# Attention pipeline: mask as a matmul, row sums applied behind the product with v, evacuations on ScalarE, second expert bias per tile, a finer order of steps

## The chip, the cores and the metric

The kernel runs on one core of a Trainium2 chip. The metric is the device time of one execution in microseconds (us). TensorE is called PE, VectorE DVE, ScalarE ACT, GpSimd POOL, and the queue that issues most transfers SP.

## What is computed

64 sequences of 64 tokens with 256 features pass four layers. Shapes below are those of the inputs.

```python
# layer 0: one of three MLPs for each sequence, chosen by `condition`, added to x, then a layer norm
# layer 1: adapter; down to 64, gelu, one of 16 matrices for each sequence, up to 256, residual, layer norm
# layer 2 (here `_ln` is a layer norm without gain)
x = _ln(src) * (1.0 + scale) + shift
q, k, v = (x @ Wq + bq), (x @ Wk + bk), (x @ Wv + bv)      # 16 heads of 16
scores = einsum('bhqd,bhkd->bhqk', q / sqrt(16), k) + attention_bias
scores = where(src_mask, -inf, scores)
ctx = einsum('bhqk,bhkd->bhqd', softmax(scores), v)
x = x + (ctx @ Wo + bo)
x = x + _gelu2((_ln(x) * g2 + beta2) @ W1 + b1) @ W2 + b2
# layer 3: layer norm, instance norm over tokens, a gain and shift for each sequence, then 8 experts, top 2
probs = softmax(h_flat @ router_w)
gates, idx = top_k(probs, 2); gates = gates / gates.sum(-1)
hid = relu(einsum('nd,edf->nef', h_flat, exp_w1) + exp_b1)
eout = einsum('nef,efd->ned', hid, exp_w2) + exp_b2
return x + einsum('ned,ne->nd', eout, combine)             # combine: the two gates, else 0
```

## The kernel before

*Three stages.* The first stage (to about 250 us in the trace) is layer 0, in 18 tiles of four sequences sorted by their condition; it writes its result to DRAM (`x1n`). The second is the attention pipeline of layers 1 and 2 and the front of layer 3. The third (from about 1166 us) is the expert stage: 71 tiles of 128 rows, each of one expert.

*The attention pipeline.* Its work unit is a group of 8 sequences (512 tokens), `NG` = 8 groups. The work on a group is cut in four streams. A is the adapter, the second layer norm, q, k and v. B is the attention and its output projection. D is the MLP of layer 2. C is the norm, the router, and the scatter of each token's row to the rows of its two experts (`rows_in`). In round i the engines work on A of group i, B of i-1, D of i-2 and C of i-3 (`LAG`). Round 0 has A alone, 1 has A and B, 2 has A, B and D, 3 to 7 have all (4 to 7 are one loop), 8 has B, D, C, 9 has D and C, 10 has C. `ORDER` (L58) is a list of steps, written out by hand; each engine goes through it in this order and issues what it has in each step, so an instruction waits behind those of earlier steps on its engine. `rounds` (L424) does this.

*PSUM.* Streams A and D share four banks (`banks_a`), B and C the other four (`banks_b`). `FILLS` (L64) names for each step the units it fills, who reads them (ACT or DVE) and in which banks. `Units` (L96) turns this into semaphore counts: `wait_free` makes PE wait until the last reader of the bank is done, `filled` and `read` are what readers and followers wait for. The four transposes of 128x128 of a unit are written by `to_rows` and `from_rows` (L645, L656).

*The steps around the change.* B.s (L727, L1442): 64 small matmuls give scores of four sequences over four banks; DVE adds `bias` (which POOL had added the mask to, `bias_mask` L2026) and takes each row's maximum; POOL subtracts it (L2038). B.e (L1127): ACT takes the exponential. B.m (L1458, L2041): DVE sums the rows and takes the reciprocal; POOL multiplies all probabilities by it (L2045). B.t transposes them to `pT`, B.p (L756, L1137) multiplies them with `vbd`, and ACT copies `ctxT`. B.o, B.r2, D.h3: projection, rows, layer norm, back to columns. A.r1 (L1389): layer norm of layer 1, gain and shift on POOL (L2021, L2023), statistics again, second layer norm (L1396). A.x2 (L1399) makes `xmT` and its high and low part (`thigh`, `tlow`), which q and k use in three f32r matmuls for one. D.h3 does so with `dhigh` and `dlow` (L1481). `normalise` (L1365) does the three layer norms whose input is in PSUM: DVE takes statistics, POOL the power -0.5 (`rstd`, L2002), DVE subtracts and multiplies. A.k and A.v (L1417, L1426) spread k and v to block-diagonal tiles on DVE, with their biases. C.tok and C.hf: instance norm on DVE with a power on POOL, `hfT`. C.ge: gates. C.ct and C.b2 (L1577, L1581): the mixture of gates is transposed and multiplied with the second biases of the experts; DVE adds that to `xres`, which SP then stores to `sums`. C.rk: rank of each token within its expert. C.scat: POOL issues eight indirect transfers.

*The expert stage.* PE does `lay`, `up`, `down` for each tile (L1036 to L1068), ACT the relu, DVE `turn`, `part_hid`, `take` (L1936 to L1963); `take` multiplies the product with the row's gate, POOL's `add` issues the transfer that adds it to `sums`. The plan of tiles is made between the pipeline and this stage (L1900 to L1929), from the last ranks.

## Time and profile before

| | us |
|---|---|
| median of 3 runs | 1668.42 |
| lowest, highest | 1665.39, 1669.65 |
| the profiled execution | 1670.17 |
| span of its instructions | 1668.4 |
| PE busy | 1308.4 (78%) |
| DVE busy | 1007.3 (60%) |
| POOL busy | 674.7 (40%) |
| ACT busy | 540.3 (32%) |

A row of a view names the line of the kernel, the engine, the operation, the tile written and those read. Tiles that are cut from one allocation go by its name: `early` holds `nrow`, `x2row`, `bias`, `kbd`, `vbd`, `ctxT` and others, `late` the MLP's hidden tile, `more` the tiles `x3T`, `n3row`, `h4T`, `hfT`, `n4row`. L1100 is the helper through which ACT's operations are made. Time that an engine idles is given with what released it. PE's durations overlap from one matmul to the next.

### The profile page before, as it was taken

Reading aid. Unit: us, or ns where it says so; the run is one execution under the profiler, and the core shown is the slowest. Engines: PE = TensorE matmul, PEld = TensorE weight load, DVE = VectorE, ACT = ScalarE, POOL = GpSimd, SP = SyncE. Lnnn points to the kernel's source line nnn. Section 1 sums busy time; section 2 is a strip of 40 time slices with the busy share of each in tenths; the row PEclk is TensorE's granted clock in tenths of the full one; section 3 lists DMA queues with packets and bytes.
Section 4 is the critical chain, followed back from the end, with each engine's and each line's share of the span. In section 5 each row is a group of like instructions: output and inputs, shape, how many; then the busy total and the mean of one; then the engine's idle time right before and its main releaser. Section 6 shows DMA issues by size and latency. Waiting matters only on the chain.

```text
span 1668.4 us, 32824 instructions
## 1 busy us (share of the span) xinstructions
PE 1308.4 (78%) x9934; PEld 1093.2 (66%) x9935; DVE 1007.3 (60%) x2297; ACT 540.3 (32%) x1121; POOL 674.7 (40%) x677
## 2 busy tenths in 40 slices
PE   3787852547878878797797868752999999999994
PEld 3787751435555655655565455531999999999994
DVE  6677761556687787878778784546344444444442
ACT  3454530113233151423314232340333333333331
POOL 5476751353434354544434351334122322232231
PEclk9898985768987978888797887775999999999997
DMA  7221114212122022223201200702677777767775
GB/s 184 62 48 41 49 38 76 39 26 39 26 39 39 26 39 41 60 38 63 38 25 25 38 26 13 240 26 71 208 196 205 193 192 197 207 191 193 201 202 143
DMA packets 152200, 158.65 MB, mean 95 GB/s; under 512 B 81226, under 2 KB 131016, under 8 KB 152072
## 3 DMA queue, kind: packets, MB, share of 16 engines
q1 hardware_dynamic: 133176, 132.18, 29.6%
q0 software_dynamic: 13584, 17.78, 6.4%
q10 hardware_dynamic: 5376, 7.87, 1.7%
q8 instruction: 36, 0.59, 0.2%
q14 instruction: 28, 0.23, 0.0%
HBM read 130.06 MB, written 31.92 MB: 97 GB/s over the span
## 4 chain that ended last, share of the span: by engine, by line
PE 54%; DVE 16%; issue 7%; POOL 6%; ACT 2%; DMA 1%; SPq 1%; POOLq 0%; DVEq 0%; ACTq 0%
PE banks_b L1065 12%; PE banks_a L636 8%; PE banks_a L1052 8%; PE banks_b L1052 7%; PE banks_a L799 6%; PE banks_a L719 3%; PE banks_b L739 2%; PE banks_b L815 2%; POOL t_rstd L2051 1%; DVE dlow L1481 1%; POOL rows_in L2058 1%; DVE more L1519 1%; PE banks_b L751 1%; POOL sc L2045 1%; PE banks_a L1040 1%
## 5 line engine op out<-in xcount | busy, mean ns | idle before, releaser
L1065 PE MATMUL banks_b<-w2high,hid_h 128*128 x568 | 166.2, 293 | 0.0
L1940 DVE COPY xsT<-banks_a 128x256 f32<-128x256 f32 x71 | 30.2, 425 | 221.1 <-PE banks_a L1040 221.1
L1065 PE MATMUL banks_b<-w2high,hid_l 128*128 x568 | 160.4, 282 | 0.0
L1065 PE MATMUL banks_b<-w2low,hid_h 128*128 x568 | 160.3, 282 | 0.0
L799 PE MATMUL banks_a<-late,wff 128*128 128x512 f32 x256 | 125.3, 652 | 21.4 <-DVE early L1376 21.4
L1100 ACT ACTIVATE hid<-banks_a,b1c 128x128 f32<-128x128 f32 x288 | 82.4, 369 | 181.5 <-PE banks_a L1052 181.5
L1052 PE MATMUL banks_a<-xsT,w1slot 128*128 128x128 f32 x1152 | 136.3, 277 | 3.8 <-DMA w1slot<-L_cond_exp_w 3.8
L2038 POOL TENSOR_TENSOR sc<-sc,smx 128x1024 f32<-128x1024 f32 x32 | 63.3, 1998 | 182.4 <-DVE smx L1454 182.4
L1052 PEld LDWEIGHTS banks_a<-xsT,w1slot 128*128 128x128 f32 x1152 | 133.6, 194 | 4.2 <-issue 4.2
L2160 POOL DMA_INDIRECT sums<-ys,idxc x71 | 111.1, 1564 | 56.2 <-POOL idxc L2157 51.5
L1052 PE MATMUL banks_b<-xsT,w1slot 128*128 128x128 f32 x1120 | 130.8, 275 | 0.0
L1100 ACT ACTIVATE hid<-banks_b,b1c 128x128 f32<-128x128 f32 x280 | 80.2, 369 | 150.0 <-PE banks_b L1052 150.0
L1052 PEld LDWEIGHTS banks_b<-xsT,w1slot 128*128 128x128 f32 x1120 | 128.2, 192 | 0.0
L2157 POOL CAST idxc<-sc 128x1 uint32 (+1 forms) x71 | 13.3, 187 | 275.9 <-DVE ys L1962 273.6
L1100 ACT ACTIVATE late<-banks_a,colv 128x512 f32<-128x512 f32 x80 | 56.4, 706 | 185.2 <-PE banks_a L636 97.2
L799 PEld LDWEIGHTS banks_a<-late,wff 128*128 128x128 f32 x256 | 53.1, 211 | 88.0 <-issue 75.6
L1065 PEld LDWEIGHTS banks_b<-w2low,hid_h 128*128 128x128 f32 x568 | 108.5, 191 | 0.0
L1065 PEld LDWEIGHTS banks_b<-w2high,hid_h 128*128 128x128 f32 x568 | 108.3, 191 | 0.0
L1065 PEld LDWEIGHTS banks_b<-w2high,hid_l 128*128 128x128 f32 x568 | 108.3, 191 | 0.0
L1954 DVE TENSOR_TENSOR hid_l<-hid,hid_h 128x512 fp32r<-128x512 f32 x142 | 91.4, 685 | 0.0
L1100 ACT ACT_TABLE_LOAD x62 | 79.5, 1283 | 17.9 <-PE banks_a L948 12.3
L2058 POOL DMA_INDIRECT rows_in<-hrow,idx x64 | 67.5, 1054 | 32.6 <-issue 18.0
(371 smaller groups left out, 3234.4 us busy)
## 6 DMA issues: line engine op xcount, KB each, us to landing
w1slot<-L_cond_exp_w SPq DMA_DIRECT2D x71, 1024.0 KB, 5.6
early<-fside_Bx16xSxS SPq DMA_DIRECT2D x64, 256.0 KB, 6.0
xs<-rows_in SPq DMA_DIRECT2D x71, 129.0 KB, 4.8
w2raw<-L_cond_exp_w SPq DMA_DIRECT2D x8, 1024.0 KB, 13.2
r_ins<-x SPq DMA_DIRECT2D x72, 64.0 KB, 2.1
early<-x1n SPq DMA_DIRECT2D x8, 512.0 KB, 4.6
sums<-xres SPq DMA_DIRECT2D x8, 512.0 KB, 3.6
x1n<-xmT ACTq DMA_DIRECT2D x36, 64.0 KB, 2.0
```

Of the source, the lines that this page charges most:

```text
L636: last = mm(o, a, b, start=(k == 0), stop=(k == len(pairs) - 1))
L719: last = mm(o, xmT[:, k, b * S:(b + 2) * S], wv[:, k, :], start=(k == 0), stop=(k == 1))
L739: last = mm(PB[b * S:(b + 1) * S, r, pr * D + c * P:pr * D + (c + 1) * P], qT[rows, c, g * S:(g + 1) * S], kbd[rows, c, g, :, :].rearrange ...
L799: last = mm(ua.bank(f"g{c}"), wf2[:, k, ck(c)], fT[:, k, :], start=(k == 0), stop=(k == FC - 1))
L815: last = mm(ub.bank("lg")[:, n * NE:(n + 1) * NE], hfT[:, k, n * P:(n + 1) * P], wrt[:, k, :], start=(k == 0), stop=(k == 1))
L1052: last = mm(bank8(2 + 2 * k + h)[:, ck(f % 4)], w1slot[k][:, c, ck(f)], xsT[:, k, ck(c)], start=(c == 0), stop=(c == 1))
L1065: last = mm(bank8(6 + k)[:, 0:D], h[:, k, f, :], w[:, bass.ds(e * FC + f, 1), :].rearrange("p a n -> p (a n)"), start=(f + n == 0), stop=( ...
L1100: return nc.scalar.activation(out, src, func, **kw)
L1954: tt(hid_l[:, k, at, :], hid[:, k, at, :], hid_h[:, k, at, :].bitcast(F32), ALU.subtract)\
L2038: g.tensor_tensor(sc[:, pr, :, :], sc[:, pr, :, :], wide, ALU.subtract)\
L2058: g.indirect_dma_start(out=rows_in, out_offset=bass.IndirectOffsetOnAxis(ap=idx[:, n, k:k + 1], axis=0), in_=hrow[:, n, k, :], in_offset=N ...
L2160: g.indirect_dma_start(out=sums, out_offset=bass.IndirectOffsetOnAxis(ap=idxc[:, k:k + 1], axis=0), in_=ys[:, k, :], in_offset=None, compu ...
```

## The change

- The mask is not added to `bias` by POOL. In B.s, PE first writes it to the four banks by a matmul with a bf16 identity (`identb`), and the scores accumulate on top.
- POOL does not scale the probabilities. ACT spreads the reciprocal row sums over each head's 16 columns (`rwide`, B.m), PE transposes that (unit `rb`), ACT copies it (`rspread`), and DVE multiplies the product with v by it on the way to `ctxT` (B.p).
- The three layer norms of `normalise` are written by ACT, as scale and shift; POOL makes the shift `nm` by one more small multiplication. DVE keeps the statistics. The copy to `xres` goes to ACT too.
- ACT evacuates k and v. The bias of k becomes a column for each half (`bkh`); that of v is multiplied with Wo once and joins that of the projection (`bo4`).
- C.ct and C.b2 are gone. In `take`, DVE adds the expert's second bias (`b2rows`, loaded once after the last D) ahead of the gate.
- A.r1 is split in A.r1, A.n1, A.s2, A.n2; B.r2 and D.r3 get B.n3 and D.n4. `ORDER` is another one; `READ_AT` tells `Units` that a bank is read in a later step.

```diff
-ORDER = ["B.s0", "D.h3", "C.h4", "A.x1", "C.tok", "B.e0", "B.m0", "D.f1a", "D.f1b", "B.bias", "A.dn", "C.hf",
-         "B.t0", "A.ex", "C.lg", "B.s1", "C.ge", "A.up", "D.f1c", "B.e1", "C.ct", "B.p0", "B.m1", "C.b2", "A.r1",
-         "D.f1d", "C.rk", "D.f2a", "D.f2b", "A.bias", "B.t1", "D.r3", "B.p1", "C.hr", "B.o", "A.x2", "B.r2",
-         "A.q", "A.k", "C.scat", "A.v0", "A.v1"]
+ORDER = ["A.x1", "D.h3", "A.dn", "B.s0", "D.f1a", "C.h4", "A.ex", "B.e0", "D.f1b", "C.tok", "D.f1c", "B.m0",
+         "A.up", "B.t0", "A.r1", "B.s1", "C.hf", "D.f1d", "A.n1", "A.s2", "B.p0", "D.f2a", "B.e1", "B.m1",
+         "A.n2", "C.lg", "D.f2b", "B.t1", "D.r3", "B.p1", "C.ge", "D.n4", "B.o", "A.x2", "C.hr", "B.r2", "C.rk",
+         "A.q", "B.n3", "A.k", "A.v0", "A.v1", "C.scat"]
...
-         "A.up": [("u0", "dve", 2), ("u1", "dve", 3)], "A.r1": [("r10", "dve", 0), ("r11", "dve", 1)],
+         "A.up": [("u0", "dve", 2), ("u1", "dve", 3)], "A.r1": [("r10", "act", 0), ("r11", "act", 1)],
...
-         "A.k": [("k0", "dve", 2), ("k1", "dve", 3)], "A.v0": [("v0", "dve", 0), ("v1", "dve", 1)],
-         "A.v1": [("v2", "dve", 2), ("v3", "dve", 3)],
-         "B.o": [("o0", "dve", 1), ("o1", "dve", 2)], "B.r2": [("r20", "dve", 3), ("r21", "dve", 0)],
+         "A.k": [("k0", "act", 2), ("k1", "act", 3)], "A.v0": [("v0", "act", 0), ("v1", "act", 1)],
+         "A.v1": [("v2", "act", 2), ("v3", "act", 3)],
...
-    FILLS[f"B.p{duo}"] = [(f"cx{duo}", "act", 0)]
+    FILLS[f"B.p{duo}"] = [(f"rb{duo}", "act", 1), (f"cx{duo}", "dve", 0)]
+READ_AT = {"A.r1": "A.n1", "B.r2": "B.n3", "D.r3": "D.n4"}
...
+        rspread = cut(6, 512, [1, GT])
+        rwide = cut(7, 512, [2, D])
...
-                sp.wait_ge(*ub.read(i + 2, "b21"))
+                sp.wait_ge(sem("xres_ready"), i + 1)
...
+            sp.wait_ge(*ua.filled(NG + 1, "r31"))
+            sp.dma_start(b2rows[:, :, :], t["L3_cond_exp_b2"].partition_broadcast(P)).then_inc(sem("b2_loaded"), 16)
...
+                m = mneg[:, part(i, TT, 2 * duo, 2), :].unsqueeze(2).broadcast_to([P, 2, 4, S])
+                for r in range(4):
+                    mm(PB[:, r, :], identb[:, :], m, start=True, stop=False)
...
-                                          kbd[rows, c, g, :, :].rearrange("p j s -> p (j s)"), start=True, stop=True)
+                                          kbd[rows, c, g, :, :].rearrange("p j s -> p (j s)"), start=False,
+                                          stop=(pr + c == 2))
...
-                        pe.wait_ge(sem("probs_ready"), half(i, duo, k // 2))
+                        pe.wait_ge(sem("exped"), half(i, duo, k // 2))
...
+                pe.wait_ge(sem("rsum_wide"), 2 * i + (duo + 1))
+                ub.wait_free(pe, i, f"rb{duo}")
+                for pr in range(2):
+                    for c in range(DC):
+                        last = nc.tensor.transpose(ub.bank(f"rb{duo}")[:, c * D + pr * P:c * D + (pr + 1) * P],
+                                                   rwide[:, pr, ck(c)], ident[:, :])
+                ub.fill(last)
...
-            def c_ct(i):
-                pe.wait_ge(sem("cmix_ready"), i + 1)
-                ub.wait_free(pe, i + 2, "ct")
-                for n in range(TT):
-                    last = nc.tensor.transpose(ub.bank("ct")[0:NE, n * P:(n + 1) * P], cmix[:, n, :], ident[:, :])
-                ub.fill(last)
-            def c_b2(i):
-                pe.wait_ge(*ub.read(i + 2, "ct"))
-                for k in range(2):
-                    ub.wait_free(pe, i + 2, f"b2{k}")
-                    for h in range(2):
-                        n = 2 * k + h
-                        last = mm(ub.bank(f"b2{k}")[:, h * D:(h + 1) * D], ctT[:, n * P:(n + 1) * P], b2e[:, :],
-                                  start=True, stop=True)
-                    ub.fill(last)
...
+            def normalise(i, u, units, s, tag, out, lag=0):
+                act.wait_ge(sem(f"{tag}_rstd"), 2 * i + 2)
+                for n in range(TT):
+                    src = u.bank(units[n // 2])[:, (n % 2) * D:(n % 2 + 1) * D]
+                    last = acts(out[:, n, :], src, ACT.Identity, bias=nm[s][:, n:n + 1], scale=rs[s][:, n:n + 1])
+                    if n % 2:
+                        u.done(last, units[n // 2])
+            def a_n1(i):
+                normalise(i, ua, ["r10", "r11"], "A", "l1", nrow)
+            def b_n3(i):
+                normalise(i, ub, ["r20", "r21"], "B", "l3", n3row)
+            def d_n4(i):
+                act.wait_ge(*ua.filled(i + 2, "r31"))
+                if not (isinstance(i, int) and i == 0):
+                    act.wait_ge(sem("x_stored"), 16 * i)
+                act.wait_ge(sem("l4_rstd"), 2 * i + 2)
+                for k in range(2):
+                    last = acts(xres[:, 2 * k:2 * k + 2, :], ua.bank(f"r3{k}").rearrange("p (a d) -> p a d", a=2), ACT.Copy)
+                last.then_inc(sem("xres_ready"), 1)
+                normalise(i, ua, ["r30", "r31"], "D", "l4", n4row)
...
+            def a_k(i):
+                for c in range(2):
+                    act.wait_ge(*ua.filled(i, f"k{c}"))
+                    src = by_seq(ua.bank(f"k{c}"))
+                    for j in range(2):
+                        last = acts(kbd[:, c, :, j, :], src, ACT.Identity, bias=bkh[:, c, j:j + 1], scale=head_half[:, j:j + 1])
+                    ua.done(last, f"k{c}")
+            def a_v(i, units):
+                if isinstance(i, int) and i == 0 and units[0] == 0:
+                    act.wait_ge(sem("vbd_cleared"), 1)
+                for n in units:
+                    act.wait_ge(*ua.filled(i, f"v{n}"))
+                    for j in range(2):
+                        rows = slice(j * S, (j + 1) * S)
+                        src = ua.bank(f"v{n}")[rows, :].rearrange("p (b a j d) -> p b a j d", b=2, j=2, d=HD)[:, :, :, j, :]
+                        b0, b1 = (b + j for b in v_seqs(n))
+                        if b1 < GB:
+                            last = acts(vbd[rows, b0:b1 + 1:2, :, j * HD:(j + 1) * HD], src, ACT.Copy)
+                        else:
+                            for h, b in enumerate((b0, 0)):
+                                last = acts(vbd[rows, b, :, j * HD:(j + 1) * HD], src[:, h], ACT.Copy)
+                    ua.done(last, f"v{n}")
...
+            def b_m(i, duo):
+                act.wait_ge(sem("rsum_ready"), half(i, duo, 1))
+                if not (isinstance(i, int) and i == 0 and duo == 0):
+                    act.wait_ge(*ub.filled(i if duo else i - 1, f"rb{1 - duo}"))
+                acts(rwide[:, :, :].rearrange("p a (h d) -> p a h d", d=HD),
+                     rsum[:, :, :].unsqueeze(3).broadcast_to([P, 2, H, HD]), ACT.Copy).then_inc(sem("rsum_wide"), 1)
...
-                act.wait_ge(*ub.filled(i, f"cx{duo}"))
-                ub.done(acts(ctxT[:, :, duo * D:(duo + 1) * D], ub.bank(f"cx{duo}").rearrange("p (c n) -> p c n", c=2),
-                             ACT.Copy), f"cx{duo}")
+                act.wait_ge(*ub.filled(i, f"rb{duo}"))
+                ub.done(acts(rspread[:, 0, :], ub.bank(f"rb{duo}"), ACT.Copy), f"rb{duo}")
...
+                if tag != "l2":
+                    ts(nm[s][:, :], mv[s][:, :, 0], -1.0, None, ALU.mult)
...
-            def normalise(i, u, units, s, tag, out, eps, before=None, lag=0):
-                srcs = [u.bank(units[n // 2])[:, (n % 2) * D:(n % 2 + 1) * D] for n in range(TT)]
+            def halves(u, units):
+                return [u.bank(units[n // 2])[:, (n % 2) * D:(n % 2 + 1) * D] for n in range(TT)]
+            def stats_of(i, u, units, s, tag, eps, lag=0):
 
                 def wait(n):
                     if n % 2 == 0:
                         v.wait_ge(*u.filled(i + lag if lag else i, units[n // 2]))
-                stats(i, s, srcs, tag, eps, wait)
-                if before:
-                    before()
-                v.wait_ge(sem(f"{tag}_rstd"), i + 1)
-                for n in range(TT):
-                    last = ts(out[:, n, :], srcs[n], mv[s][:, n, 0:1], rs[s][:, n:n + 1], ALU.subtract, ALU.mult)
-                    if n % 2:
-                        u.done(last, units[n // 2])
+                stats(i, s, halves(u, units), tag, eps, wait)
...
-                v.wait_ge(sem("bias_masked"), 2 * i + (duo + 1))
+                wait_apart(v, sem(f"bias_loaded{duo}"), 64 * i + 64)
...
+            def b_p(i, duo):
+                wait_apart(v, *ub.read(i, f"rb{duo}"))
+                v.wait_ge(*ub.filled(i, f"cx{duo}"))
+                ub.done(tt(ctxT[:, :, duo * D:(duo + 1) * D], ub.bank(f"cx{duo}").rearrange("p (c n) -> p c n", c=2),
+                           rspread[:, 0, :].rearrange("p (c n) -> p c n", c=2), ALU.mult), f"cx{duo}")
...
-                def keep():
-                    if not (isinstance(i, int) and i == 0):
-                        wait_apart(v, sem("x_stored"), 16 * i)
-                    for k in range(2):
-                        last = cp(xres[:, 2 * k:2 * k + 2, :], ua.bank(f"r3{k}").rearrange("p (a d) -> p a d", a=2))
-                    last.then_inc(sem("xres_ready"), 1)
-                normalise(i, ua, ["r30", "r31"], "D", "l4", n4row, EPS, keep, 2)
+                stats_of(i, ua, ["r30", "r31"], "D", "l4", EPS, 2)
...
-                for k, a in enumerate((gp, gd)):
-                    last = tt(cm[:, k, :, :], oh[:, k, :, :], a[:, :].unsqueeze(2).broadcast_to([P, TT, NE]), ALU.mult)
-                after(last, "gate_step", 5 * i + 5)
-                tt(cmix[:, :, :], cm[:, 0, :, :], cm[:, 1, :, :], ALU.add).then_inc(sem("cmix_ready"), 1)
...
+                else:
+                    v.wait_ge(sem("b2_loaded"), 16)
+                e = v.value_load(meta[0:1, 0, part(t_, 1)], min_val=0, max_val=NE - 1)
+                after(tt(ys[:, k, :], bank8(6 + k)[:, 0:D], b2rows[:, bass.ds(e, 1), :].rearrange("p a n -> p (a n)"), ALU.add),
+                      "y_biased", t_ + 1)
                 v.wait_ge(sem("info_kept"), t_ + 1)
-                ts(ys[:, k, :], bank8(6 + k)[:, 0:D], info[:, part(t_, 1), 1:2].rearrange("p a b -> p (a b)"), None, ALU.mult)\
+                ts(ys[:, k, :], ys[:, k, :], info[:, part(t_, 1), 1:2].rearrange("p a b -> p (a b)"), None, ALU.mult)\
                     .then_inc(sem("y_copied"), 1)
...
+                if tag != "l2":
+                    wait_apart(g, sem(f"{tag}_rstd"), 2 * i + 1)
+                    g.tensor_tensor(nm[s][:, :], nm[s][:, :], rs[s][:, :], ALU.mult).then_inc(sem(f"{tag}_rstd"), 1)
...
-            def bias_mask(i, duo):
-                wait_apart(g, sem(f"bias_loaded{duo}"), 64 * i + 64)
-                for pr in range(2):
-                    m = mneg[:, part(i, TT, 2 * duo + pr, 1), :]
-                    last = g.tensor_tensor(bias[:, duo, pr, :, :], bias[:, duo, pr, :, :], m.broadcast_to([P, H, S]), ALU.add)
-                last.then_inc(sem("bias_masked"), 1)
...
-            def b_m(i, duo):
-                for pr in range(2):
-                    g.wait_ge(sem("rsum_ready"), half(i, duo, pr))
-                    wide = rsum[:, pr, :].unsqueeze(2).broadcast_to([P, H, S])
-                    g.tensor_tensor(sc[:, pr, :, :], sc[:, pr, :, :], wide, ALU.mult)\
-                        .then_inc(sem("probs_ready"), 1)
```

## Rows read from the trace of the kernel before

**Rows 1.** Busy time by stretch: length, busy by engine, clock, DMA share, GB/s
```profile
320.60:398.80 78.20, 43.38 (x414) 30.91 (x414) 46.57 (x86) 15.06 (x18) 32.74 (x25) 0.76 0.21 34
398.80:483.70 84.90, 68.76 (x510) 45.99 (x509) 56.76 (x105) 25.70 (x32) 34.59 (x26) 0.88 0.19 32
483.70:580.90 97.20, 80.28 (x567) 55.09 (x566) 77.21 (x173) 31.73 (x41) 45.40 (x35) 0.84 0.23 44
...
876.40:975.50 99.10, 81.20 (x568) 55.89 (x569) 76.79 (x173) 31.72 (x41) 45.39 (x35) 0.83 0.20 37
975.50:1055.20 79.70, 56.39 (x395) 38.77 (x393) 54.24 (x122) 27.42 (x35) 26.14 (x15) 0.81 0.09 29
1055.20:1107.50 52.30, 43.43 (x155) 29.33 (x155) 20.18 (x87) 14.47 (x21) 11.69 (x11) 0.79 0.49 161
1107.50:1166.50 59.00, 12.69 (x58) 9.85 (x58) 37.11 (x95) 19.50 (x16) 33.33 (x20) 0.50 0.18 63
...
1180.00:1640.00 460.00, 460.00 (x4009) 460.00 (x4008) 203.55 (x484) 158.45 (x555) 135.77 (x206) 1.00 0.72 196
```

**Rows 2.** Timeline of PE, round of 677 to 776: start, us, operation [idle before]
```profile
686.80 0.73 PE L636 MATMUL banks_a<-dhigh,whigh 128*128 128x512 f32 x2 [4.08 <-DVE dlow L1481]
...
689.64 1.05 PE L636 MATMUL banks_a<-dlow,whigh 128*128 128x512 f32 x2
690.50 0.91 PE L636 MATMUL banks_a<-dhigh,wlow 128*128 128x512 f32 x2
...
692.63 0.62 PE L636 MATMUL banks_a<-dhigh,whigh 128*128 128x512 f32 x2
...
703.45 3.58 PE L815 MATMUL banks_b<-wrt,more 128*128 128x8 f32 x16 [4.45 <-DVE more L1522]
...
717.79 0.91 PE L636 MATMUL banks_a<-dhigh,wlow 128*128 128x512 f32 x2
...
730.27 16.57 PE L799 MATMUL banks_a<-late,wff 128*128 128x512 f32 x32 [3.58 <-DVE early L1376]
...
760.57 1.22 PE L636 MATMUL banks_a<-thigh,whigh 128*128 128x512 f32 x2 [3.56 <-DVE tlow L1414]
...
765.85 0.79 PE L636 MATMUL banks_a<-thigh,whigh 128*128 128x512 f32 x2
```

**Rows 3.** Groups by shape, same round: count, busy us, mean ns, idle before
```profile
L2031 POOL TENSOR_TENSOR early<-early,mspace 128x1024 f32<-128x1024 f32 x4 | 8.5, 2132 | 0.0
L2045 POOL TENSOR_TENSOR sc<-sc,rsum 128x1024 f32<-128x1024 f32 x4 | 7.5, 1898 | 6.4 <-DVE rsum L1463 6.4
L1396 DVE TENSOR_SCALAR early<-early,mv_A,rs_A 128x256 f32<-128x256 f32 x4 | 5.0, 1307 | 1.1 <-POOL rs_A L2004 1.1
L1519 DVE TENSOR_TENSOR more<-more,t_mul 128x512 f32<-128x512 f32 x2 | 3.3, 1674 | 0.0
L1376 DVE TENSOR_SCALAR more<-banks_a,mv_D,rs_D 128x256 f32<-128x256 f32 x4 | 1.9, 539 | 0.0
L1515 DVE TENSOR_TENSOR t_mul<-t_rstd,sty 128x16 f32<-128x16 f32 x1 | 1.8, 1765 | 0.2 <-POOL t_rstd L2051 0.2
L1522 DVE TENSOR_TENSOR more<-more,t_add 128x512 f32<-128x512 f32 x2 | 1.3, 689 | 0.1
```

**Rows 4.** The page's groups, whole span: count, busy us, mean ns, idle before
```profile
L1100 ACT ACTIVATE hid<-banks_a,b1c 128x128 f32<-128x128 f32 x288 | 82.4, 369 | 181.5 <-PE banks_a L1052 181.5
...
L1100 ACT ACTIVATE late<-banks_a,colv 128x512 f32<-128x512 f32 x80 | 56.4, 706 | 185.2 <-PE banks_a L636 97.2
```

**Rows 5.** Timelines of POOL and PE in the last round, with C alone
```profile
1116.79 2.93 POOL L2051 TENSOR_TENSOR t_rstd<-t_var,mhalf 128x16 f32<-128x16 f32 x1
...
1138.27 1.01 PE L838 MATMUL banks_b<-ident,cmix 128*8 128x128 f32 x4 [11.75 <-DVE cmix L1558]
1140.15 3.74 PE L847 MATMUL banks_b<-b2e,ctT 8*128 8x256 f32 x8 [0.86 <-DVE ctT L1579]
```

**Rows 6.** Timeline of DVE in one expert tile, behind `take`
```profile
1201.49 0.42 DVE L1940 COPY xsT<-banks_a 128x256 f32<-128x256 f32 x1 [2.94 <-PE banks_a L1040]
```

134 lines of the change are left out of this document (59 added, 75 removed), and 3 rows, old and new, of tables (FILLS, VECS).

## The prediction

> **What bounds the kernel now.** I read the busy table by stretch first, cut at the starts of B.s0 on VectorE (DVE), so that one stretch is one round of the attention pipeline [rows 1]. Five full rounds take 97.2 to 99.1 us each, 491.8 us together, and in none is an engine full: TensorE (PE) is busy 80 to 81 us, DVE 77, GpSimd (POOL) 45, ScalarE (ACT) 32, at a granted clock of 0.83 to 0.84. The expert stage behind them is different: PE is busy for all of its 460 us at clock 1.00, so nothing that leaves PE's matmuls there alone can speed it up.
>
> Then the timeline of PE in one full round [rows 2]. There are four long stalls, 4.08, 4.45, 3.58 and 3.56 us, each released by DVE: `dlow` of D.h3, `hfT` of C.hf, the normalisation of A.r1, `tlow` of A.x2. With short ones they are 18 us. The first, second and fourth are followed by matmuls at half rate: a line of two f32r matmuls lasts 1.05 us there and 0.62 us later. Slow, they start 0.43 us apart (689.64 to 690.50, for two); fast, it must be 0.43 / 2 less for each, 0.22. The slow stretches run from 686.8 to 691.4, from 703.5 to 718.7 and from 760.6 to 765.9, 25 us together. At full rate the same work would take half to 0.55 of that, about 14 us. So 11 us of the 81 are the price of the low clock, 1.2 instead of 2.4 GHz, and the round's work at full clock is 70 us.
>
> Last the groups by shape of that round [rows 3], for why DVE is late. The same fp32 work costs it far more beside a POOL operation: 1307 ns for 128x256 (L1396, under the mask addition) against 539 (L1376, even from PSUM), 1674 for 128x512 (L1519) against 689 (L1522), 1765 for 16 columns (L1515).
>
> **Part by part, one full round.**
> *POOL* loses four mask additions (8.5 us) and four scalings (7.5); it gains three multiplications of 128x4. No row has those: they cost between nothing and the power of 128x16, 2.9 us [rows 5]; a quarter of the columns and a simpler operation, so I take 0.3. POOL falls from 45 to 30 us.
> *DVE* loses three normalisations (four of 539 ns each, pipelined 1.9), and, priced by L1522's 0.69 for 128x512, four evacuations of k (2.8), eight half-size ones of v (3), two copies to `xres`, one to `ctT`, two additions of the second bias (3.4 for the five): 15 us. It gains two products with the spread row sums (0.7 each) and three negations. That is 14 us less, and freed from the mask addition L1396 costs 1.9 at most, 3 us less: DVE goes from 77 to about 60.
> Here the Trainium skill, SBUF — State Buffer, section on the ports, bears on it: VectorE operations with two SBUF inputs, or in a two-port mode, and GpSimd operations exclude each other for a whole instruction. Rows L1519 and L1396 agree. By that page C.hf is not freed at all but must wait for what POOL has running; the walk below goes by that, too, from rows L1519 and L1515.
> *ACT* gains 12 normalisations of 128x256, 4 evacuations of k, 9 of v, 2 of `xres`, 2 wide copies; the two copies of `cx` come back on `rb`. For 128x256 the bounds are 0.37 (128x128) and 0.71 us (128x512) [rows 4]; I take 0.45, a third of the way as its columns are. 21 x 0.45 + 4 x 0.7 + 4 x 0.7 = 15 us. In the new order Exp and the two Gelus change places five times a round instead of seven; these two loads I leave out. ACT ends at 47 us, not the bound.
> Against the move speaks the Trainium skill, VectorE: DVE Perf Modes, section on the TRN2 errata: each ScalarE instruction pays a fixed cost, so pieces should be large. By its table the 128x256 piece from PSUM is an estimated 0.36 us; 12 of them would be 4.3 us instead of my 5.4.
> *PE* loses `ct` and `b2`: 1.01 + 3.74 us at the low clock of the tail [rows 5], half of it at the full one, 2.4, and up to 0.9 of waiting. It gains 8 mask matmuls of 512 columns and 8 transposes. A bf16 matmul of this size isn't in the trace: bounds are an f32r one at full and at low clock, 0.22 and 0.43 us [rows 2]; I take 0.22, since no long stall stands before B.s0 now, 1.8 us, and 1.0 for the transposes, priced as eight quarter-size fp32 ones at half a slow `ct` transpose each. Net +0.4.
>
> *What is late next.* I walk the new ORDER with these durations. A.x1 must wait 1 us for v3's evacuation. D.h3 is followed by A.dn and B.s0, 4 us of PE work, which covers ACT's four outputs and `dlow`: the 4.08 goes. f1a, h4, ex, f1b, f1c, up, t0, r1, s1, f1d and p0 follow with waits of about 1 us, to 30 us. C.hf now stands behind s1, with POOL centring and then scaling x2: by L1515 and L1519 it takes 9 us and ends at about 39, while PE is in f2a until 38: 1 us of the 4.45 stays. A.n1 to A.n2 lie beside f2a, so the 3.58 goes. Then lg and f2b, to 51; t1, r3, p1, a wait of 1.5 for the product on DVE, o, to 60; x2, hr, r2 with 1.7 for ACT's `hrow` copies. `tlow` still takes DVE 4 us behind x2, with hr and r2 beside it: 1 us stays, 2 in doubt. Waits are about 8 us. Of the slow-clock price I keep 4: fewer long stalls, but q and k follow one. 70 + 0.4 + 8 + 4 = 82, and 2 us for handovers between engines that the walk leaves out (loop rounds in the trace are 1.5 longer than unrolled ones): 84 us. Five rounds save 5 x 14.4 = 72.
>
> *Other rounds* [rows 1]. Head: group 0 alone runs A only; L1396 shrinks by 3 us, the rest is as long: -3. The first round with B (78.2 us) is a chain, PE busy 43: I get 74, -4. The second (84.9, no C) loses two of its stalls: -9. The round without A (79.7): five waits and `b2` go, -13. The last D (52.3): `ct`, `b2` -4, but `xres` copies now stand ahead of ACT's normalisation, +2: -2. In the last C (59.0), the power of C.tok waits on POOL for eight scatters until 1116.79 [rows 5]. They start behind ACT's `hrow` copies, which now wait for D.n4: two copies to `xres` (1.4), four normalisations (1.8), less what already lay there: +3 to +5, +4. In return `ct` and `b2` between 1138.27 and the ranks at 1144.54 go: -6. Together -33.
>
> *Expert stage* [rows 6]. Each tile's product gets one more pass over 128x256 and an index read on DVE: by the 539 and 689 ns of rows 3 0.5 to 0.7 us; the read no row shows, 0 to 1 (below nothing neither can go: both are added on the same engine). Behind the product DVE idles 2.94 us, from 1198.55 to 1201.49, until PE has transposed the next tile. So 71 tiles cost nothing; without that cover it would be 71 x 1 us. Only the last tiles show it: +1. The load of `b2rows` (1 MB) has the time from the last D to the first product. Its broadcast needs no PE.
>
> **Sum.** The profiled execution took 1670.2 us, its span 1668.4; the median of the runs is 1668.4, 1.8 lower. -72 - 33 + 1 = -104: span 1564, execution 1566, median about 1565.
>
> **Rivals.**
> *A. The stalls go, the clock doesn't.* The short waits at x1, hf, o, hr and x2 keep the granted clock where it is, and ACT's in-order queue (p1, ge, n4, hr, q, n3, k, v) adds some at the round's end, where it frees banks for PE. For it: the slow stretch of 15 us began behind one stall of 4.45. Against: three of four long ones have cover. Then a round is 70 + 0.4 + 11 + 8 + 2 = 91, saving 7 x 5 = 35, with 2 to 4 more where the queue on ACT adds: 20 in the worst; the other rounds keep two thirds of their 33: 1668 - 35 - 22 + 1 = 1612, or 1627 at worst. 25%.
> *B. Slower: the array spends most of a round at the low clock.* One mechanism: PE waits a little at every step, since the finer steps hand over between ACT, DVE and POOL more often. With the share f of the work slow, a round is 8 + 70 x (1 + 0.85 f). It is slower than now from f = 0.35 in the full rounds, and the whole kernel, which has 33 us from elsewhere, from 98.4 + 6.4 us, f = 0.45; today f is 0.18. At f = 0.6 a round is 114, the kernel 1668 + 78 - 33 = 1713; at 0.5, 1685. For it: f1 and q stand right behind stalls. Against: PE's busy share rises. 7%.
> *C. It does not unload what it says.* POOL's additions and scalings might have been hidden anyway, so that only `ct`, `b2` and the tail count: rounds 97, the kernel at 1668 - 7 - 20 = 1641; if the added waits eat that too, no change. Against it: the mask addition alone lengthens L1396 by 3 us, ahead of x2. 7%, 4 of them for no change.
> *D. Better.* If the low clock's price vanished, a round would be 78 to 80: 1540. 4%.
>
> **Chances and range.** Forecast, 1540 to 1590: 57%. A 25, B 7, C 7, D 4. The range of 8 in 10 is 1535 to 1622: it holds the forecast, half of D and most of A, some 79%. The unknown costs lie inside: mask matmuls at 0.43 give 8 x 0.21 = 1.7 a round, 8 in all; ACT at 0.71 gives 21 x 0.26 = 5.5 a round beside PE's work, at worst 27. Faster by over 0.3% (what a measurement of this kernel can tell from no change): 0.89; within: 0.04; slower: 0.07.
>
> **What would show it.** Round length at B.s0: 84. PE idle for hf and A.r1 under 1.5 us each, dlow near 0; the tlow stall at 1 to 3. Granted clock 0.9 or more in the full rounds. L1396's successor under 500 ns each. POOL about 30 us, DVE 60, ACT 47 a round. No `b2` gap before the plan; expert tiles unchanged at 6.66 us. The forecast is wrong if ACT's evacuation of banks, rather than PE, ends the round, or if C.hf ends after 41 us of the round.

## The result and the profile after

The changed kernel takes 1515.5 us (median of 4 runs, 1510.6 to 1518.8); the kernel before, timed beside it, takes 1669.0. The ratio is 0.908, with a 95% interval of 0.905 to 0.911. The forecast of 1565 had the sign right and the size wrong: 153.5 us went, not 104, and the time lies below the range of 1535 to 1622. The profiled execution's span is 1512.6 us.

Busy time by stretch of the changed kernel, cut at the starts of B.s0 on DVE as in [rows 1]. B.s0 now stands behind A.x1, D.h3 and A.dn, so a cut lies some 5 us of PE's work later; the lengths of rounds compare as they are, but the head now takes in A.x1 and A.dn of the next group, and the round without A leaves out a D.h3. Columns: length, then busy time of PE, weight loads, DVE, ACT and POOL, then the granted clock, the DMA share and GB/s.

```profile
317.60:386.70 69.10, 45.53 (x437) 32.55 (x435) 34.85 (x71) 26.00 (x44) 17.42 (x19) 0.83 0.17 39
386.70:459.00 72.30, 66.04 (x525) 44.33 (x525) 38.43 (x83) 38.89 (x62) 18.66 (x21) 0.98 0.16 37
459.00:537.40 78.40, 72.05 (x571) 49.04 (x571) 54.44 (x144) 42.19 (x69) 29.50 (x30) 0.96 0.21 55
...
616.50:695.50 79.00, 72.10 (x571) 49.39 (x571) 54.28 (x145) 42.44 (x69) 29.40 (x30) 0.96 0.20 53
...
852.90:911.00 58.10, 46.93 (x394) 32.30 (x394) 37.62 (x109) 26.99 (x42) 15.39 (x12) 0.92 0.19 64
911.00:944.50 33.50, 29.92 (x106) 19.10 (x104) 10.78 (x51) 11.95 (x17) 8.19 (x7) 0.89 0.53 189
944.50:1009.30 64.80, 10.31 (x76) 9.08 (x77) 41.69 (x114) 22.73 (x25) 33.94 (x23) 0.54 0.25 76
1022.00:1482.00 460.00, 460.00 (x4005) 460.00 (x4004) 224.28 (x553) 157.87 (x554) 140.47 (x205) 1.00 0.65 196
```

The reader is to see three things. A full round is 79 us (77.0 to 80.4), of which PE is busy 72 at a clock of 0.96 in the first three; before, it was 98 with 81 busy at 0.83. The second stretch is short in the same way. And the expert stage is as full of PE as it was.

Against the boundaries of before, with the starts of B.s0 at 317.55, 386.68, 458.97 and 852.87 us and the end of the last f2b at 943.7:

| stretch | before, us | after, us | difference | forecast |
|---|---|---|---|---|
| head, to the first B.s0 | 320.6 | 317.6 | -3 | -3 |
| first round with B | 78.2 | 69.1 | -9 | -4 |
| second round | 84.9 | 72.3 | -13 | -9 |
| five full rounds | 491.8 | 393.9 | -98 | -72 |
| round without A and last D, to the end of f2b | 125.4 | 90.8 | -35 | -15 |
| last C, to the first expert product | 71.3 | 70.6 | -1 | -2 |
| expert stage and end | 496.2 | 498.4 | +2 | +1 |

The waits of PE in one full round of the changed kernel, the counterpart of [rows 2]: all stalls over 0.3 us. Columns: start, us, operation, in brackets the idle time before it and its releaser.

```profile
648.69 3.58 PE L836 MATMUL banks_b<-wrt,more 128*128 128x8 f32 x16 [2.75 <-DVE more L1562]
666.15 3.70 PE L644 MATMUL banks_b<-early,wat 128*128 128x512 f32 x8 [1.12 <-DVE early L1508]
673.60 1.06 PE L660 MATMUL banks_b<-ident,more 128*128 128x128 f32 x8 [1.81 <-ACT hrow L1110]
675.33 0.73 PE L644 MATMUL banks_a<-thigh,whigh 128*128 128x512 f32 x2 [0.34 <-DVE tlow L1479]
675.90 0.62 PE L644 MATMUL banks_a<-tlow,whigh 128*128 128x512 f32 x2
...
689.07 0.66 PE L669 MATMUL banks_a<-ident,early 128*128 128x128 f32 x4 [0.35 <-ACT early L1110]
```

The stalls for dlow and for the normalisation are gone, tlow's is down from 3.56 to 0.34, and the line of q behind it lasts 0.62 us where it was 1.05: it runs at the high clock at once. This holds for the first three full rounds. In the fourth the same three waits (1.12, 1.81, 0.34) end in slow lines, and from the first matmul of q to the first of v it is 7.19 us instead of 5.58; in the fifth the transposes ahead of q are slow (1.91 us at 833.00 for 1.06 here):

```profile
754.08 0.85 PE L644 MATMUL banks_a<-thigh,whigh 128*128 128x512 f32 x2 [0.34 <-DVE tlow L1479]
754.73 1.06 PE L644 MATMUL banks_a<-tlow,whigh 128*128 128x512 f32 x2
```

So the length of the last wait alone doesn't say whether the clock falls.

DVE's timeline of C.hf in that round, the counterpart of L1515 and L1519 in [rows 3]:

```profile
638.74 0.97 DVE L1555 TENSOR_TENSOR t_mul<-t_rstd,sty 128x16 f32<-128x16 f32 x1
639.82 1.75 DVE L1556 SCALAR_TENSOR_TENSOR t_mm<-t_sum,t_mul 128x16 f32<-128x16 f32 x1
641.79 2.10 DVE L1557 TENSOR_TENSOR t_add<-sty,t_mm 128x16 f32<-128x16 f32 x1 [0.22 <-DVE t_mm L1556]
643.81 3.43 DVE L1559 TENSOR_TENSOR more<-more,t_mul 128x512 f32<-128x512 f32 x2
647.34 1.29 DVE L1562 TENSOR_TENSOR more<-more,t_add 128x512 f32<-128x512 f32 x2
```

It takes 9.9 us and ends at 648.6, 32 us behind B.s0 and some 39 behind A.x1 (which starts 7.4 us ahead of B.s0, 688.07 to 695.5): the walk's 9 and 39 us were right. But PE is through with f2a at 645.9, 37 us behind A.x1 where the walk had 38, and so waits 2.75 us and not 1.

### The profile page after: what moved, and what is told of

It is laid out like the page before. It is cut to its first block, busy times and chain, and to the rows that moved or that the text cites. A ratio compares the mean times of both kernels' runs of the same rounds, so it can differ in the third digit from the quotient of the medians.

```text
span 1512.6 us, 33342 instructions
## 1 busy us (share of the span) xinstructions
PE 1244.1 (82%) x9974; PEld 1047.6 (69%) x9975; DVE 853.0 (56%) x2148; ACT 626.3 (41%) x1338; POOL 551.4 (36%) x638
## 4 chain that ended last, share of the span: by engine, by line
PE 62%; DVE 11%; POOL 4%; issue 4%; ACT 3%; DMA 1%; SPq 1%; POOLq 0%; DVEq 0%; ACTq 0%
PE banks_b L1075 13%; PE banks_a L644 11%; PE banks_a L1062 9%; PE banks_b L1062 8%; PE banks_a L820 5%; PE banks_a L727 3%; PE banks_b L644 2%; PE banks_b L765 2%; PE banks_b L836 2%; PE banks_b L752 1%; DVE more L1559 1%; ACT early L1110 1%; POOL rows_in L2083 1%; PE banks_a L1050 1%; PE banks_b L744 1%
## 5 line engine op out<-in xcount | busy, mean ns | idle before, releaser
L2182 POOL DMA_INDIRECT sums<-ys,idxc x71 | 117.1, 1649 | 56.0 <-POOL idxc L2179 51.3
L2070 POOL TENSOR_TENSOR sc<-sc,smx 128x1024 f32<-128x1024 f32 x32 | 60.2, 1901 | 131.8 <-DVE smx L1494 131.8
L1995 DVE TENSOR_TENSOR ys<-banks_b,b2rows 128x256 f32<-128x256 f32 x71 | 30.2, 425 | 82.9 <-issue 43.5
```

The source lines that it names most:

```text
L2070: g.tensor_tensor(sc[:, pr, :, :], sc[:, pr, :, :], wide, ALU.subtract)\
L2182: g.indirect_dma_start(out=sums, out_offset=bass.IndirectOffsetOnAxis(ap=idxc[:, k:k + 1], axis=0), in_=ys[:, k, :], in_offset=None, compu ...
```

## The experiments

"Load" below means which engine does the mask, the scaling, the normalisations, k and v; "cut" means that n1, s2, n2, n3 and n4 stand apart from their statistics in the order. Ratios are against the kernel before, with 95% intervals.

### Order and load, each alone

`old_order`: the changed kernel's work in the order of before.

```diff
-ORDER = ["A.x1", "D.h3", "A.dn", "B.s0", "D.f1a", "C.h4", "A.ex", "B.e0", "D.f1b", "C.tok", "D.f1c", ...
+ORDER = ["B.s0", "D.h3", "C.h4", "A.x1", "C.tok", "B.e0", "B.m0", "D.f1a", "D.f1b", "A.dn", "C.hf",
+         "B.t0", "A.ex", "C.lg", "B.s1", "C.ge", "A.up", "D.f1c", "B.e1", "B.p0", "B.m1", "A.r1", "A.n1",
+         "A.s2", "A.n2", "D.f1d", "C.rk", "D.f2a", "D.f2b", "B.t1", "D.r3", "D.n4", "B.p1", "C.hr", "B.o",
+         "A.x2", "B.r2", "B.n3", "A.q", "A.k", "C.scat", "A.v0", "A.v1"]
```

> The changed kernel with every edit of its steps kept, but the steps in the order of the kernel before (the new steps n1, s2, n2, n3 and n4 right behind the step that they were cut from; bias, ct and b2 gone). Theory U, the unloading of POOL and DVE bought the time and the order only little: 1515 to 1550 us, a full round at most 83, granted clock 0.9 or more. Theory O, the new order bought it (PE work stands ahead of dlow, C.hf lies elsewhere): 1600 us or more, a round of 90 or more with stalls over 3.5 us for dlow and hf again and the clock near 0.85. I hold neither in full: D.h3 to f1a has only C.h4 and x1 between it again, so the stall for dlow comes back with 2 to 4 us, and I expect 1565, a round of 86.

Measured: 1700.8 us, ratio 1.020 (1.018 to 1.022), 34 us slower than the kernel before, which took 1666.8 beside it.

`before_new_order`: the kernel before in the new order, `C.ge`, `C.ct` and `C.b2` ahead of `D.r3`; PE's wait for `wsel` in A.ex also stands behind two other waits.

```diff
-ORDER = ["B.s0", "D.h3", "C.h4", "A.x1", "C.tok", "B.e0", "B.m0", "D.f1a", "D.f1b", "B.bias", "A.dn", "C.hf", ...
+ORDER = ["A.x1", "D.h3", "A.dn", "B.s0", "D.f1a", "C.h4", "A.ex", "B.e0", "D.f1b", "C.tok", "B.bias", "D.f1c",
+         "B.m0", "A.up", "B.t0", "A.r1", "B.s1", "C.hf", "D.f1d", "B.p0", "D.f2a", "B.e1", "B.m1", "C.lg",
+         "D.f2b", "A.bias", "C.ge", "C.ct", "B.t1", "C.b2", "D.r3", "B.p1", "B.o", "A.x2", "C.hr", "B.r2",
+         "C.rk", "A.q", "A.k", "A.v0", "A.v1", "C.scat"]
```

> The kernel before with its steps in the new order as far as its waits let it (its own bias, ct and b2 steps kept; ct and b2 ahead of D.r3). Nothing is taken from POOL or DVE. Theory U: 1645 us or more, a round of 95 or more. Theory O: 1590 us or less, a round of 87 or less. The sum of both parts alone should be near the whole if they don't need each other; if each alone brings little, the two were needed together. I expect 1630: the mask additions still hold DVE's two-input operations, and the normalisation of r1 still stands between stats and x2 on DVE, so PE waits 3 to 4 us there.

Measured: 1702.6 us, ratio 1.021 (1.019 to 1.023), 36 us slower. The first run lies in Theory O's range and this one in Theory U's, so neither order nor load brings the gain alone, and neither theory foresaw a loss. The thought that parts add up fell too: 34 us worse and 36 us worse, with the cut steps, make 153 us better together.

PE's timeline in a round of `old_order` (first three lines) and DVE's of `before_new_order` with PE's longest wait (last two) show what is late:

```profile
701.90 1.21 PE L644 MATMUL banks_a<-dhigh,whigh 128*128 128x512 f32 x2 [4.07 <-DVE dlow L1527]
...
742.94 17.00 PE L820 MATMUL banks_a<-late,wff 128*128 128x512 f32 x32 [5.17 <-ACT late L1110]
...
770.21 6.72 PE L644 MATMUL banks_b<-early,wat 128*128 128x512 f32 x8 [5.15 <-DVE early L1508]
```

```profile
728.63 1.41 DVE L1358 BATCH_NORM_STATS2 st_A<-early 128x6 f32<-128x256 f32 x4 [4.87 <-POOL early L2023]
...
735.62 1.94 PE L768 MATMUL banks_b<-pT,early 128*32 128x64 f32 x64 [12.38 <-DVE sc L1448]
```

The loads are light in `old_order` (DVE 53 us of a round of 106), but engines wait inside their queues: f2 waits 5.17 us for a Gelu that stands behind ACT's wait for nm_A, and in the other kernel DVE waits 4.87 us for POOL's x2 with the score sums of B.s1 queued behind.

### The cut steps

`merged`: the changed kernel with the five steps back beside their statistics; `merged_r1`: only those of r1.

```diff
-         "A.up", "B.t0", "A.r1", "B.s1", "C.hf", "D.f1d", "A.n1", "A.s2", "B.p0", "D.f2a", "B.e1", "B.m1",
-         "A.n2", "C.lg", "D.f2b", "B.t1", "D.r3", "B.p1", "C.ge", "D.n4", "B.o", "A.x2", "C.hr", "B.r2", "C.rk",
+         "A.up", "B.t0", "A.r1", "A.n1", "A.s2", "A.n2", "B.s1", "C.hf", "D.f1d", "B.p0", "D.f2a", "B.e1", "B.m1",
+         "C.lg", "D.f2b", "B.t1", "D.r3", "B.p1", "C.ge", "D.n4", "B.o", "A.x2", "C.hr", "B.r2", "C.rk",
```

(`merged` also has "D.n4" behind "D.r3" and "B.n3" behind "B.r2".)

> The changed kernel in its new order, but with n1, s2 and n2 right behind A.r1, n4 behind D.r3 and n3 behind B.r2, that is with the waits for POOL and ACT as near to the statistics as in the kernel before. The load of each engine is as in the changed kernel. Theory S (in both kernels that came out at 1700 us, DVE or ACT stands in its queue and waits for the chain of r1, 5 us for POOL's x2 alone, with score sums, Gelus or hf queued behind it; cutting r1 in steps with other work between them is what the new order needs): at least 5 us a round, 1560 to 1620. Rival L, the lighter load of POOL and DVE is enough: 1515 to 1535. I expect 1580.

Measured: 1625.3 us, ratio 0.975 (0.972 to 0.978), 110 us more than the changed kernel: Theory S, a little beyond its range.

> The changed kernel with only n1, s2 and n2 put right behind A.r1, and n3 and n4 left where the change puts them. The kernel with all five moved took 1625 us, 110 more than the changed one, and its trace has two long waits of PE in a round, 11.97 us for the score sums of B.s1 at B.p0 and 6.18 for the product of cx at B.o. Theory R: both come from the chain of r1 and of r3 one each, so this one costs the 12 us wait less what it had before, 8 rounds x 8 to 10 = 65 to 80, 1580 to 1595. Rival: r1's chain carries it all, 1615 to 1630, or n4 does, under 1540. I expect 1590.

Measured: 1565.2 us, ratio 0.939 (0.938 to 0.941): +50. The other 60 come with n3 and n4, more than the split that I expected. Part of the 12 us wait is paid back: C.hf now falls into it, and PE's 2.75 us for hf and the slow lines behind them are gone (busy 70.3 us at 0.94). DVE's timeline of `merged_r1`, and PE's line that waits for it:

```profile
586.62 1.41 DVE L1423 BATCH_NORM_STATS2 st_A<-early 128x6 f32<-128x256 f32 x4 [8.27 <-POOL early L2064]
...
589.92 1.38 DVE L1461 TENSOR_SCALAR early<-early,mv_A,rs_A 128x256 f32<-128x256 f32 x4 [1.13 <-POOL rs_A L2040]
591.22 2.35 DVE L1488 TENSOR_TENSOR sc<-banks_b,early 128x1024 f32<-128x1024 f32 x2
...
593.71 1.09 PE L775 MATMUL banks_b<-ident,early 128*128 128x128 f32 x4 [11.97 <-DVE sc L1488]
```

DVE stands idle for 8.27 us, the whole chain from the row statistics over ACT's normalisation to POOL's x2, while the score sums behind it could have run. PE's wait of 11.97 us follows from it, and no engine is any fuller. In `merged` ACT stands in the same way for nm_D (3.55 us, at 730.25) with the copy of rb queued behind, and B.o waits 6.17 us at 734.57.

`spread`: the kernel of `old_order` with A.r1 earlier, n1 and s2 behind D.f1d, n2 between f2a and f2b, n4 and n3 later.

> The old order of the changed kernel's steps (1700.8 us) with the chain of r1 spread: A.r1 four steps earlier, n1 and s2 behind D.f1d, n2 between f2a and f2b, n4 and n3 one or two steps later. Theory S: most of the stalls of 5.17 (Gelus behind n1) and 3.5 go, 1580 to 1630. Rival O', the places of D.h3, B.s0 and C.hf matter more: 1670 or more. I expect 1620.

Measured: 1636.0 us, ratio 0.982 (0.979 to 0.985). Spreading alone brings 65 us in the old order, a little less than Theory S had, but not by the stalls that it named: f2 still waits 4.59 us (5.17 before) and the transposes of r1 4.98 (3.53), while the 5.15 for the product of cx is gone. The other 120 us are the rest of the order.

### The moved work

`mask_pool` (the edit, with the step that does it placed behind C.tok and D.f2b):

```diff
-                m = mneg[:, part(i, TT, 2 * duo, 2), :].unsqueeze(2).broadcast_to([P, 2, 4, S])
-                for r in range(4):
-                    mm(PB[:, r, :], identb[:, :], m, start=True, stop=False)
+            def bias_mask(i, duo):
+                ...
+                    last = g.tensor_tensor(bias[:, duo, pr, :, :], bias[:, duo, pr, :, :], m.broadcast_to([P, H, S]), ALU.add)
```

> The changed kernel with the mask added by POOL again (four additions of about 2.1 us a round, none of them awaited at once) and without the mask matmuls on PE. POOL goes from 29 to 38 us a round, PE loses 1.5 us. Theory U (POOL's operations hold DVE's two-input ones, and that reaches PE): 2 to 6 us a round more, 1530 to 1560 us. Rival, the mask addition was hidden and only PE's added work counts: a round 1 to 2 us shorter, 1500 to 1512. I expect 1535.

Measured: 1514.7 us, ratio 0.909 (0.907 to 0.910). POOL is at 38 us a round instead of 29, and the time stays. In the new order the mask addition was hidden: of the change, this part brings nothing that can be told, and costs nothing. Within the profiled execution the five full rounds are 389.2 us instead of 393.9, as the rival had it (PE is busy 70.4 us in one), and the head and the first two rounds 4.7 us longer; why these are longer no run shows.

`scale_pool`:

```diff
-                        pe.wait_ge(sem("exped"), half(i, duo, k // 2))
+                        pe.wait_ge(sem("probs_ready"), half(i, duo, k // 2))
-    FILLS[f"B.p{duo}"] = [(f"rb{duo}", "act", 1), (f"cx{duo}", "dve", 0)]
+    FILLS[f"B.p{duo}"] = [(f"cx{duo}", "act", 0)]
```

> The changed kernel with the probabilities scaled by POOL between Exp and the transposes again, cx copied by ACT, and without the spread row sums (8 transposes on PE, four wide copies on ACT, two products on DVE less). POOL goes from 29 to 37 us a round, and the chain from Exp to the transposes gets two scalings of 1.9 us. Theory U: 2 to 6 us a round more, 1530 to 1560. Rival, the scalings lay beside PE's f1 and f2 work and cost nothing: 1505 to 1518, since PE has 1.2 us a round less. I expect 1540.

Measured: 1530.9 us, ratio 0.918 (0.917 to 0.920): +15. The scaling lies on the chain from Exp to the transposes, and PE waits for `sc` from POOL, 1.47 and 0.84 us a round.

`norm_dve` (FILLS of r1, r2, r3 say "dve"; DVE's n1, n3, n4 do what ACT's did) and `kv_dve` (FILLS of k, v say "dve"):

```diff
+                    last = ts(out[:, n, :], src, mv[s][:, n, 0:1], rs[s][:, n:n + 1], ALU.subtract, ALU.mult)
-                    last = acts(out[:, n, :], src, ACT.Identity, bias=nm[s][:, n:n + 1], scale=rs[s][:, n:n + 1])
```

> The changed kernel with the three normalisations of 128x256 (12 operations a round) and the two copies to xres done by DVE again, at the places of n1, n3 and n4 in the order. DVE gets 7 to 8 us a round more and ACT 9 less. Theory D (it is DVE's in-order queue that made PE wait in the kernel before, and this is a main part of its load): 3 to 8 us a round, 1540 to 1580. Rival, DVE has 24 us of slack in a round of 79, so it costs under 2 us a round: 1510 to 1530. I expect 1540.

Measured: 1541.4 us, ratio 0.923 (0.921 to 0.925): +26. It is not DVE's load (57 us of a round of 84.9) but its queue: n1 stands behind C.hf there, and PE waits for the bank that it reads. So 26 us is the price at this place in the order, which was made for ACT; no run tries another. The line of PE in a round of `norm_dve`:

```profile
657.47 10.13 PE L820 MATMUL banks_a<-late,wff 128*128 128x512 f32 x16 [6.93 <-DVE early L1458]
```

> The changed kernel with k and v evacuated by DVE again (13 operations a round, some 6 us), at the end of the round. Theory D: DVE works off k and v when it should already take the first score sum and dlow of the next round, so PE waits at the start of the round: 3 to 8 us a round, 1540 to 1580. Rival, A.x1, D.h3 and A.dn on PE cover it: 1510 to 1525. I expect 1530.

Measured: 1512.9 us, ratio 0.907 (0.905 to 0.909): no difference from the changed kernel that can be told. The move of k and v to ACT is worth nothing here.

`all_back`: the four edits above together.

> The changed kernel in its new order and with its finer steps, but with the work where the kernel before had it: mask added by POOL, probabilities scaled by POOL, normalisations, xres, k and v done by DVE. What stays of the change is the order, the cut steps, and the second bias in the expert tiles. Theory S (order and cut steps carry the gain; the engines' loads of 45 and 77 us had room in a round of 80): the sum of the single runs, 1515 - 1 + 15 + 26 - 3 = 1552, within 15 us. Rival U (the loads only matter together, when DVE comes near 75 us of an 80 us round): 1580 to 1620. I expect 1565.

Measured: 1617.5 us, ratio 0.970 (0.969 to 0.972). The single prices sum to 1552, so 65 us come only when the loads act together (DVE 67.7, POOL 45.0 in a round of 95.5), as Rival U had it. PE waits 5.51 us for POOL's scaling where `scale_pool` has 1.47 and 0.84, and 7.71 for n1. PE's lines in that round:

```profile
683.35 3.90 PE L760 MATMUL banks_b<-ident,sc 128*128 128x128 f32 x16 [5.51 <-POOL sc L2105]
...
701.81 8.84 PE L808 MATMUL banks_a<-late,wff 128*128 128x512 f32 x16 [7.71 <-DVE early L1439]
```

The table of what was run, in us (the load of `all_back` is that of before but for ct, b2 and the second bias; the order of `before_new_order` is new as far as its steps allow):

| load | order | steps | time |
|---|---|---|---|
| old | old | not cut (before) | 1668 |
| new | old | not cut (`old_order`) | 1701 |
| old | new | not cut (`before_new_order`) | 1703 |
| new | new | not cut (`merged`) | 1625 |
| new | old | cut (`spread`) | 1636 |
| old | new | cut (`all_back`) | 1617 |
| new | new | cut (after) | 1515 |

### The price of a stall

`stall2` and `stall5` lengthen the path to q by two or five more computations of the second half of tlow:

```diff
+                for n in range(2):
+                    after(last, "again", 2 * i + (n + 1))
+                    last = tt(tlow[:, 1, :], xmT[:, 1, :], thigh[:, 1, :].bitcast(F32), ALU.subtract)
```

> The changed kernel with the second half of tlow computed two times more, 0.69 us and a little each, 1.4 to 1.6 us ahead of q, k and v in each of eight rounds; PE has been idle there for 0.34 us, so it comes to a stall of about 1.9 us. Theory K, a stall this short leaves the granted clock alone: the time grows by what is added, 8 x 1.5 = 12, 1527 us, and q's first matmuls stay at 0.62 us a line of two. Rival, each stall costs clock in proportion: 8 x 3 = 24, 1540.

Measured: 1531.3 us, ratio 0.917 (0.915 to 0.919).

> The same with five repetitions, 3.5 to 3.9 us a round, a stall of about 4.1 us, as long as those of the kernel before. Theory K, a stall of 3.5 us and more brings the matmuls behind it to 1.2 GHz (1.05 us a line of two), for 5 to 11 us of the round: 8 x (3.7 + 3 to 5) = 54 to 70, 1570 to 1585. Rival, the low clock of the kernel before had to do with its busy share as a whole and one stall a round does not bring it back: 8 x 3.7 = 30, 1545. I expect 1575.

Measured: 1551.4 us, ratio 0.930 (0.928 to 0.932). PE's timeline of `stall2`, then of `stall5`:

```profile
686.46 1.22 PE L644 MATMUL banks_a<-thigh,whigh 128*128 128x512 f32 x2 [1.93 <-DVE tlow L1482]
687.47 1.05 PE L644 MATMUL banks_a<-tlow,whigh 128*128 128x512 f32 x2
...
689.78 0.63 PE L644 MATMUL banks_a<-tlow,whigh 128*128 128x512 f32 x2
...
693.44 6.21 PE L727 MATMUL banks_a<-wat,xmT 128*128 128x256 f32 x28
```

```profile
701.12 1.22 PE L644 MATMUL banks_a<-thigh,whigh 128*128 128x512 f32 x2 [3.68 <-DVE tlow L1482]
...
708.93 6.20 PE L727 MATMUL banks_a<-wat,xmT 128*128 128x256 f32 x28
```

From the first matmul of q to the first of v it is 5.58 us in the changed kernel (675.33 to 680.91), 6.98 in `stall2` and 7.81 in `stall5`. So the slow start costs 1.40 us behind a stall of 1.93 and 2.23 behind one of 3.68. A full round of `stall2` is 82.1 us (604.36 to 686.46), 3.0 more for 1.6 us of added stall; one of `stall5` 85.2, 6.2 more for 3.3. My claim that a short stall leaves the clock alone fell; what stands is that in these rounds the added stall costs nearly twice its length. The whole kernel shows less than eight times that (16 and 36 us): the first full round grows by 1.3 us in `stall2` and the last two by 1.5 and 1.9, and in the last two the changed kernel has slow lines at q or just ahead of it already.

### The tail

The last C of the changed kernel, in the timelines of POOL and of DVE:

```profile
965.82 2.93 POOL L2076 TENSOR_TENSOR t_rstd<-t_var,mhalf 128x16 f32<-128x16 f32 x1
968.73 8.94 POOL L2162 TENSOR_TENSOR w2low<-w2raw,w2high 128x2048 fp32r<-128x2048 f32 x2
```

```profile
968.78 8.93 DVE L1555 TENSOR_TENSOR t_mul<-t_rstd,sty 128x16 f32<-128x16 f32 x1 [8.89 <-POOL t_rstd L2076]
```

POOL's subtraction for w2low starts as soon as the power is done, and DVE's 16 columns last as long as it. Before, it started at 1122.90, behind DVE's C.hf, since w2high came late. But it did its harm there too, a step further on: a cast of C.lg, 0.17 us elsewhere, ends with POOL's subtraction at 1133.9. POOL's line and then DVE's, before:

```profile
1122.90 11.00 POOL L2140 TENSOR_TENSOR w2low<-w2raw,w2high 128x2048 fp32r<-128x2048 f32 x2 [3.18 <-ACT w2high L1100]
```

```profile
1129.51 4.42 DVE L1536 CAST mif<-mi 128x8 f32<-128x8 uint32 x1
```

`tail_a`: DVE computes these two parts of w2low as well, behind the plan.

```diff
-            rounds(steps, NG + 2, "C", {"C.tok": low2})
+            rounds(steps, NG + 2, "C")
-            for e in range(3, NE - 2):
+            for e in range(3, NE):
```

> The changed kernel with the two parts of w2low that POOL computed in the last round given to DVE, behind the plan. In the trace of the changed kernel DVE's t_mul of C.hf lasts 8.93 us, from 968.78 to 977.71, and POOL's subtraction for w2low 8.94 us, from 968.73 to 977.67. Theory P (the two exclude each other, so that the last C.hf waited for POOL): t_mul lasts 0.2 us, lg starts 8.8 us earlier, 1506 to 1508. DVE's two further parts, 4.6 us, fit into the 6.3 us in which it is idle before the first tile. Rival, the plan or the scatters end last and take the gain back: 1512 to 1516. I expect 1507.

Measured: 1505.8 us, ratio 0.903 (0.901 to 0.905). DVE's timeline has

```profile
968.56 0.18 DVE L1554 TENSOR_TENSOR t_mul<-t_rstd,sty 128x16 f32<-128x16 f32 x1 [8.90 <-POOL t_rstd L2075]
```

8.75 us less, and it reaches the end.

`tail_b`: the power of the last C.tok ahead of the scatters of the group before.

```diff
+            rounds({s: f for s, f in steps.items() if s != "C.scat"}, NG + 1, "DC")
+            c_tok(NG - 1)
+            c_scat(NG - 2)
+            c_scat(NG - 1)
```

> The same, and POOL's power for the last C.tok moved ahead of the scatters of the group before. The trace of the changed kernel has t_var ready at 957.7 and the power start at 965.82, behind eight scatters. Theory: 8 us more, 1498 to 1501. Rival: the scatters of the group before now stand ahead of DVE's reuse of hrow in the last C.ge and hold it up, so that 2 to 8 us of it come back: 1501 to 1507. I expect 1499.

Measured: 1502.4 us, ratio 0.901 (0.899 to 0.903): 3.4 of the 8 us, in the rival's range and by its cause. The power itself lasts 4.88 us beside DVE's w2low, 2 more than in `tail_a`, and DVE waits 3.18 us in the last C.ge, until the scatters of the group before have read hrow. POOL's and DVE's lines:

```profile
956.83 4.88 POOL L2075 TENSOR_TENSOR t_rstd<-t_var,mhalf 128x16 f32<-128x16 f32 x1 [8.79 <-DVE t_var L1549]
```

```profile
976.51 0.17 DVE L1591 COPY hrow<-tok 128x4 f32<-128x4 f32 x1 [3.18 <-DMA rows_in<-hrow,idx]
```

### C.hf, and the best version

`best1`: `tail_b` with k and v on DVE.

> The kernel with both repairs of the tail (1502.4 us) and k and v evacuated by DVE (2.6 us less on the changed kernel, inside the intervals). If the two add, 1500; if the gain of the second was scatter of the runs, 1502 to 1503.

Measured: 1501.6 us, ratio 0.901 (0.899 to 0.902), as `tail_b`.

`hf_early`:

```diff
-         "A.up", "B.t0", "A.r1", "B.s1", "C.hf", "D.f1d",
+         "A.up", "B.t0", "A.r1", "C.hf", "B.s1", "D.f1d",
```

> The same with C.hf one place earlier on every engine, ahead of B.s1. In the trace of the changed kernel C.hf on DVE lies beside POOL's centring and its two products for x2: t_mul 0.97, t_mm 1.75, t_add 2.10 us for 16 columns each, 1753 ns for 128x512, and PE waits 2.75 us for it and starts f2b at the low clock. Theory P: ahead of B.s1, with POOL idle, C.hf takes 3 us instead of 10, the wait goes, and a full round is 2 to 4 us shorter: 1480 to 1487. Rival: the first score sum of B.s1 comes 3 to 4 us later, and Exp, transposes and products behind it, so that PE waits for them instead: 1500 or more. I expect 1490.

Measured: 1492.1 us, ratio 0.895 (0.894 to 0.897), the fastest of all: 23 us below the changed kernel. One round of it, then DVE's t_mul, PE's wait at B.p0, and the router product:

```profile
611.67:690.11 78.44, 70.10 (x571) 48.18 (x572) 54.32 (x158) 36.98 (x56) 29.11 (x30) 0.98 0.20 54
```

```profile
628.94 0.18 DVE L1576 TENSOR_TENSOR t_mul<-t_rstd,sty 128x16 f32<-128x16 f32 x1
...
634.81 0.63 PE L775 MATMUL banks_b<-ident,early 128*128 128x128 f32 x4 [2.50 <-DVE sc L1509]
...
643.37 1.85 PE L836 MATMUL banks_b<-wrt,more 128*128 128x8 f32 x16
```

C.hf takes 3.3 us (628.94 to 632.3) with POOL nearly idle, and the product with wrt 1.85 us instead of the 3.58 behind the stall. PE is busy 70.1 us, 2 less: 3.4 less at wrt and f2b, and 1.5 more at q, which now starts slow behind the same 0.34 us:

```profile
668.39 1.22 PE L644 MATMUL banks_a<-thigh,whigh 128*128 128x512 f32 x2 [0.34 <-DVE tlow L1478]
669.41 1.05 PE L644 MATMUL banks_a<-tlow,whigh 128*128 128x512 f32 x2
```

Ahead of it PE waited 1.23, 1.48 and 1.81 us in this round, 1.12 and 1.81 in the changed kernel's. Both theories were half right: the score sums come later and PE waits 2.50 us for them, so a full round in the middle gains only 0.6 us (79.1 to 78.5). Of the 9.5 us against `best1`, 1.2 come in the head, 3.5 in the first full round and 2.9 in the fourth.

### The second bias in the tiles

`no_b2`:

```diff
-                after(tt(ys[:, k, :], bank8(6 + k)[:, 0:D], b2rows[:, bass.ds(e, 1), :]..., ALU.add),
-                      "y_biased", t_ + 1)
```

> The changed kernel without the addition of the second bias in the expert tiles and without its index read (the part of the result that comes from the second bias of the experts is left out). Theory of the prediction: the additions of 71 tiles lie in the idle time of DVE ahead of the next turn, only the last tiles show one, 1514 to 1516 us. Rival: they cost 0.03 us or more a tile, through the scatter additions that start later or through the fall of DVE's idle time: 1513 or less; in full view of PE, 0.8 us a tile, it would be 1455. I expect 1514.

Measured: 1513.6 us, ratio 0.908 (0.906 to 0.909), the same as with it (0.908). The addition (425 ns for 128x256) and its index read are hidden from PE in all 71 tiles: from the first product to the last matmul it is 474.4 us without them and 474.3 with them. What they cost lies behind the last matmul, from where it is 22.3 us to the end without them, 24.0 with them.

## Why the prediction was right and wrong

*What failed, in short.* The sum of a full round had 10 us of waits and handovers (6.9 measured) and 70.4 us of work at full clock (68.7), which makes 24 of the 52 us by which the span is shorter than forecast. The round without A and the last D had no slow-clock price at all; some 15 us of it went, and the stretch is 20 us off. The first two rounds add 9.

*What bounds.* Right: no engine was full, PE's stalls and the low clock behind them made the round. In every kernel looked into above the time moves with PE's waits, and in none is another engine full.

*The full-clock work, 70 us.* 1.7 too large. In the changed kernel's round the slow lines behind hf cost 3.4 us (3.58 for 1.85 at wrt, 8.81 for 7.11 in f2b, the shorter times from `hf_early`), so of 72.1 busy 68.7 are full-clock work, the added work in it; `hf_early` has 70.1 busy less 1.5 at q, the same. I had read the third stall of [rows 2] as one without slow matmuls behind it. But f2 there lasts 16.57 us for 32 matmuls, and 13.98 in the round without A of the same kernel, where it follows no stall. So the low clock cost some 13 us of a round, not 11.

*The slow-clock price, kept at 4 us.* Near in size, 3.4, and at another place: I put it at q and k, and it lies behind hf, where I had 1 us of waiting and no price. At q it appears only in the last two full rounds.

*Waits of 8 and handovers of 2.* 6.9 us together. tlow's stall, 1 to 3 in the forecast, is 0.34: PE's 1.81 us for `hrow` lie beside DVE's 4.4 us from x2 to tlow, and the walk had counted both. The handovers that I added for loop rounds don't show. These 3 us, the 1.7 of work and 0.6 of price make the 5 us by which the round is shorter than 84, 26 for five. C.hf's stall went the other way, 2.75 against 1.

*The round without A and the last D.* The largest error for its length, -35 against -15. I took off waits and ct and b2, but no slow-clock price, though [rows 1] show clocks of 0.81 and 0.79 there. PE's busy time fell from 99.8 us in the two stretches of before to 76.9. Of these 23, ct and b2 are 7.3 (0.65 + 3.78 + 0.60 + 2.27) and 3 are work outside the cuts of after (D.h3, r3 and the transposes of hr); against them stand 2.7 of new mask matmuls and transposes. So some 15 us are the price that I left out. Rounds one and two, -9 and -13 against -4 and -9, have the same sign.

*The head.* -3 against -3 is luck of the cut: with the load of after and the cut of before, the first B.s0 of `old_order` starts at 310.8 us, 10 earlier than before.

*Last C.* -1 against -2, from two errors that cancel: from the router product to the first scatter it is 14 us shorter (25.3 to 10.8), not 6, since besides ct and b2 some 6 us of DVE standing beside POOL's w2low are gone from there; and ahead of it, from h4 to the router product, it is 13.5 us longer (15.5 to 29.0). Of these the scatters, which start 2.2 us behind h4 instead of 1.8 ahead of it, are the 4 of the forecast, and POOL's w2low, which now lies there, takes 8.8. I had looked at the scatters, and not at what becomes ready for POOL once ACT is earlier.

*Expert stage.* +2 against +1, and at the place that I named: behind the last matmul it is 24.0 us to the end, 22.1 before and 22.3 in `no_b2`, while first product to last matmul is the same within 0.3.

*Moved work.* Costs of single operations came out near or below (0.48 us a normalisation against 0.45; a round has POOL 29.4 against 30, DVE 54 against 60, ACT 42 against 47; A.n2, L1396's successor, 387 ns an operation where below 500 was said). Their worth did not: I argued that POOL's mask addition stood in DVE's way, and without the move the time is the same; k and v likewise. Scaling and normalisations are worth 15 and 26.

*The rivals.* Rival D had the number, a round of 78 to 80, which I gave 4%, but not by its mechanism: most of the price that I had kept, 3.4 us, stayed. Rival A's premise, that short waits can keep the clock low, is true in some rounds (q in `hf_early` and in the fourth full round), not in others with the same waits; on the whole there were fewer. Rival C's premise holds for the mask addition and no further. Rival B was real as a mechanism, though by waits more than by clock: `old_order` and `before_new_order`, with the same steps in other places, are slower than before, from in-order queues that stand and wait.

*What none of my steps had.* The forecast sums parts, and these parts don't sum: any one of load, order and cuts left old costs 100 us or more of the 153. I costed the walk for the new order only, which is why the time came near at all; read as reasons, its parts would mislead.

## What to carry to other kernels

In a kernel of in-order queues, ask of each step which wait it holds and what is queued behind it; cutting a step at its wait and putting other work between was worth 110 us here with no engine's load changed, while moving 8.5 us of hidden work a round from POOL was worth nothing. Look behind every TensorE stall for slow lines, and in every stretch where the clock stands below 1, short last rounds included: in a full round here added stalls of 1.6 and 3.3 us cost 3.0 and 6.2. And when an engine gets earlier, look for what becomes ready beside the critical path: a bulk operation of POOL can hold a 0.2 us operation of DVE for all of its 9 us.

## What the runs showed of the hardware

- DVE and POOL held each other in both directions: t_mul of 128x16 lasted 8.93 us beside two POOL subtractions of 4.48 each, one behind the other, 0.18 without them, and POOL's power 4.88 us beside DVE's subtraction against 2.93. Of the first the prediction had only the small form, 1.77 us. By the Trainium skill, SBUF — State Buffer, section "SBUF: two separate sides", a DVE operation with two inputs in SBUF and a GpSimd operation that reads SBUF exclude each other for a whole instruction; by that rule, the trace agrees, and here one DVE operation stood through two of POOL's.
- A stall of 1.93 us, with 1.4 us of work between it and one of 1.81, brought the next matmuls to 1.2 GHz for 3.3 us (1.05 us a line), one of 3.68 for 5.1 us. I had expected none up to 3.5 us. But behind 0.34 us they were fast in the second and third full round of the changed kernel and slow in its fourth, and slow in four of `hf_early`, where PE had waited 1.6 us more just ahead. What decides it stays open: the last wait alone does not.
